# Expert tiles of the first four chunks between the scan and the last routing, and ring slots refilled with weights one at a time

## The edit

The sequences are scanned one after the other instead of by turns. The lists of the first four chunks are loaded in the last chunk, and from them a first table of nine tiles (`SURE`, the number of full tiles that four chunks hold whatever the routing) is made. These tiles run right behind the scan. The last chunk's layer norm, transpositions, logits, ranks and the second loading of the lists are put between the steps of the first five of them on every engine, and the table of the other 30 tiles is made in step 2. All rings now lie in the upper three quarters of W2; the 24 slots are refilled one by one as the last items leave them, and W1 and the first quarter of W2 are loaded in 20 pieces between the loads of C in the first chunks. W1 of the first tile is copied by ACT, both transposed tiles share one PSUM range, and the running counts are made by a scan instead of one addition for each tile.

```diff
+SURE = -(-(BATCHES[0][1] * TC - E * (P - 1)) // P)
+HEAD = 12
+LATE = (("xnr0", NQ - 1), ("xnr1", NQ - 1), ("route", NQ - 1), ("rank", NQ - 1), ("lists", 1))
...
-        ring_at = (E // 2) * KH * D
-        late_at = (E // 2) * H
+        ring_at = (E // 4) * KH * D
...
-        hps = [WW[:, 0:1024], YY[:, :]]
-        xTps = [bank[2], bank[3]]
+        hps = [WW[:, 0:1024], WW[:, 1024:2048]]
+        xTps = YY[:, 0:D]
...
+                    if q == NQ - 1 and n == 13:
+                        load_lists(0)
+                    if 0 <= N * q + n - NB < 20:
+                        load_weights(N * q + n - NB)
...
+            def refill_rings():
+                end = ITEMS * NQ
+                for g in range(end - 2 * NHC, end + 4):
+                    if g == end - NA - 3:
+                        eng.wait_ge(s_wv, end)
+                        eng.dma_start(b2_sb[:, 0:band_at], b2[:, 0:band_at]).then_inc(s_b2, 16)
+                    if end - NA <= g < end:
+                        eng.wait_ge(s_h, g + 1)
+                        refill(AT + g % NA)
+                    if g < end and g % KD and g // KD + NB >= N * NQ and CT + g // KD % NB < RINGS:
+                        wait(eng, s_hc, vector_before(g + 1))
+                        wait(eng, s_Cs, pool_before(g + 1))
+                        refill(CT + g // KD % NB)
+                    if g < end and pooled(g) and pool_before(g) + NH >= POOL_BEFORE[-1]:
+                        eng.wait_ge(s_hcp, pool_before(g) + 1)
+                        refill(HB + pool_before(g) % NH)
+                    if 0 <= g - 4 - (end - NHC):
+                        eng.wait_ge(s_y, g - 4 + 1)
+                        refill(HC + (g - 4) % NHC)
...
             for q in range(NQ):
                 chunk(q)
-            store_rows(NQ - 1, B - 1, NC - 1)
-            eng.wait_ge(s_y, ITEMS * NQ)
-            eng.wait_ge(s_hl, POOL_BEFORE[-1] // KD - 1)
-            eng.dma_start(w1_sb[:, 1, late_at:], w1[:, 1, late_at:]).then_inc(s_w, 16)
-            eng.dma_start(w2_sb[:, ring_at:], w2[:, ring_at:]).then_inc(s_w2b, 16)
-            eng.dma_start(b2_sb[:, :], b2).then_inc(s_b2, 16)
-            eng.wait_ge(s_scat, 16 * TI * NQ)
-            eng.dma_start(lists_in.rearrange("p (a c) -> p a c", c=P),
-                          lists.rearrange("(a p c) o -> p a (c o)", p=P, c=P)).then_inc(s_lists, 16)
+            refill_rings()
+            store_rows(NQ - 1)
+            load_lists(1)
...
# POOL, last chunk, and its steps of the tiles
+                    if last and n > 12:
+                        gather(n - 13, n - 13, 0)
+                        b1_copy(n - 13, n - 13)
...
+                if isinstance(t, int) and t == 0:
+                    rstd(1, NQ)
+                if isinstance(t, int) and t < 3:
+                    if t == 0:
+                        eng.wait_ge(s_lists, 16)
+                    enlist(1, range(16 + 4 * t, 20 + 4 * t))
                 put(t, u)
+                if isinstance(t, int) and t == 2:
+                    enlist(2, range(28, NT))
...
# PE
+            fill("turn", 0)
...
             def outputs(t, u):
+                if isinstance(t, int) and t == 0:
+                    eng.wait_ge(s_w2a, 16 * 4)
+                    eng.wait_ge(s_w2b, 16 * RINGS)
...
-            keep_busy(48)
-            eng.wait_ge(s_table, 1)
-            turn_x(0, 0, 0)
             hidden(0, 0)
-            turn_x(1, 1, 0)
-            eng.wait_ge(s_w2a, 16)
-            eng.wait_ge(s_w2b, 16)
+            for g in range(ITEMS * NQ - 4, ITEMS * NQ):
+                add_y(g)
             def step(t, u, r):
...
+                if isinstance(t, int) and t == 1:
+                    fill("xnr1", NQ - 1)
                 outputs(t, u)
+                if isinstance(t, int) and t == 0:
+                    fill("xnr0", NQ - 1)
+                if isinstance(t, int) and t == 1:
+                    fill("route", NQ - 1)
+                if isinstance(t, int) and t == 2:
+                    fill("rank", NQ - 1)
+                if isinstance(t, int) and t == 4:
+                    fill("lists", 1)
...
# DVE, last chunk, and its steps of the tiles
+                    if last and (j, gap) == (10, 1):
+                        first_table()
                     if last and (j, gap) == (26, 0):
+                        keep_ids(0)
+                    if last and (j, gap) == (27, 0):
                         choose(1, ("u01", 7))
+                    if last and (j, gap) == (30, 1):
+                        eng.wait_ge(s_full, HOP["turn", 0] + 1)
+                        eng.tensor_copy(z[0][:, :], spot("turn", 0)).then_inc(s_xT, 2)
...
                 finish(t, u, r)
+                if isinstance(t, int) and t == 1:
+                    logits(NQ - 1)
+                if isinstance(t, int) and t == 2:
+                    place_tokens(2)
+                    last_table()
+                if isinstance(t, int) and t == 4:
+                    keep_ids(1)
```

More of the change, by code:

```diff
@@ L34 @@
 NT = NQ * TI
+KEPT = [m // N % NC < NC - 1 for m in range(N * NQ)]
+KEPT_POOL = [0, *accumulate(k and POOLED[KD * m] for m, k in enumerate(KEPT))]
+KEPT_VECTOR = [0, *accumulate(k and not POOLED[KD * m] for m, k in enumerate(KEPT))]
+POOL_PAIRS = [m for m in range(N * NQ) if POOLED[KD * m]]
 BAND = P + 1
@@ L88 @@
         READ[_hop] = ("lg", _q + 1)
+    elif _name == "lists":
+        READ[_hop] = ("ids", _q + 1)
+    elif _name == "turn":
+        READ[_hop] = ("xT", 2)
     elif _name == "rank":
@@ L125, in expert_tiles @@
 def expert_tiles(eng, step):
-    for u in range(4):
-        step(u, u, 0)
-    with eng.Fori(1, MT // 4) as r:
+    for t in range(HEAD):
+        step(t, t % 4, t // 4)
+    with eng.Fori(HEAD // 4, MT // 4) as r:
         for u in range(4):
@@ L182, in ring @@
             return w2_sb[:, a:a + TC]
[L184 to L188, removed]
+        HB, HC, AT, CT = 0, NH, NH + NHC, NH + NHC + NA
+        A = [ring(AT + i) for i in range(NA)]
+        hb = [ring(HB + i) for i in range(NH)]
+        hc = [ring(HC + i) for i in range(NHC)]
+        RINGS = (E * KH * D - ring_at) // TC
+        CbX = sb("CbX", [P, (CT + NB - RINGS) * TC])
+        Cb = [ring(CT + i) if CT + i < RINGS else CbX[:, (CT + i - RINGS) * TC:(CT + i - RINGS + 1) * TC]
+              for i in range(NB)]
         def hb_of(g):
@@ L196, in last_of_pair @@
             return w2_sb[:, a:a + KD * TC].rearrange("p (h t) -> p h t", h=KD)[:, :, TC - 1]
-        Csb = [sb(f"Csb{i}", [P, TC]) for i in range(NCS)]
+        Csbs = sb("Csb", [P, NCS * TC])
+        Csb = [Csbs[:, i * TC:(i + 1) * TC] for i in range(NCS)]
         bands = [b2_sb[:, i * TI * BAND:(i + 1) * TI * BAND].rearrange("p (i t) -> p i t", t=BAND)
@@ L237, in build @@
         onehot = sb("onehot", [P, 4 * TI, E], BF16)
-        run = sb("run", [P, NT + 1, E])
+        runs = [stx[:, 0:E * (LEVELS + 1)]] + [sb(f"run{a}", [P, E * ((b - a) * TI + 1)])[:, :]
+                                               for a, b in BATCHES[1:]]
+        run = [r.rearrange("p (e k) -> p e k", e=E) for r in runs]
         slotu = sb("slotu", [P, NT], U32)
@@ L242, in build @@
         xT = [z[0][:, 0:D], z[0][:, D:2 * D]]
-        w1c = [[xnTs, xins[1]], [xins[0], xnrTs]]
-        yo = [mag[:, i * D:(i + 1) * D] for i in range(4)]
-        mrow = [row[:, i, :] for i in range(4)]
+        w1c = [[xnTs[:, :], xins[0][:, :]], [xins[1][:, :], Csbs[:, 0:H]]]
+        yo = [CbX[:, i * D:(i + 1) * D] for i in range(4)]
+        mrow = [bcds[:, :], mag[:, 0:2 * D], mag[:, 2 * D:4 * D], Csbs[:, H:H + 2 * D]]
         b1c = [sb(f"b1c{i}", [P, KH]) for i in range(4)]
@@ L250, in build @@
         ntok = col("tri", 24, 24 + E)
+        early = col("tri", 120, 120 + E)
         red = col("tri", 32, 33)
@@ L342, in build @@
         s_xT = sem("xT_copied")
+        s_w1c0 = sem("w1_of_first_tile_copied")
         s_w1c = sem("w1_copied")
@@ new lines, in load_lists, with refill @@
+            def load_lists(i):
+                eng.wait_ge(s_scat, 16 * TI * (BATCHES[0][1], NQ)[i])
+                if i:
+                    wait_read(eng, "lists", i - 1)
+                eng.dma_start(lists_in.rearrange("p (a c) -> p a c", c=P),
+                              lists.rearrange("(a p c) o -> p a (c o)", p=P, c=P)).then_inc(s_lists, 16)
+            def refill(i):
+                a = ring_at + i * TC
+                eng.dma_start(w2_sb[:, a:a + TC], w2[:, a:a + TC]).then_inc(s_w2b, 16)
@@ L429, in _ @@
             eng.memset(ones_bf[:, :], 1.0).then_inc(s_pconst, 1)
-            for b in range(B):
-                eng.memset(hlast[b][:, :], 0.0).then_inc(s_pconst, 1)
             eng.memset(cbrow[:, :, N:N + 1], 1.0).then_inc(s_pconst, 1)
             eng.memset(farf, FAR).then_inc(s_far, 1)
-            eng.wait_ge(s_pconst, 7)
+            eng.wait_ge(s_pconst, 5)
             own = {"n": 0}
@@ L532, in emit @@
                         rstd(1, q)
[L533 to L548, removed]
```

(148 more changed lines are left out.)

202 lines of the change are left out of this document (120 added, 82 removed).

## The program it belongs to

```python
def _selective_scan(A_bar, B_bar, C):            # D = 256 channels, N = 16 states
    def step(h, inputs):
        a_t, b_t, c_t = inputs
        h = a_t * h + b_t
        return (h, jnp.einsum('bdn,bn->bd', h, c_t))
    ...

def _L0_attn_ref(x, W_B, W_C, W_dt1, W_dt2, b_dt2, log_A, D_skip):   # x: 2 x 2048 x 256
    B_t, C_t = x @ W_B.T, x @ W_C.T
    dt = softplus((x @ W_dt1.T) @ W_dt2.T + b_dt2)
    A = -jnp.exp(log_A)
    A_bar = jnp.exp(dt[..., None] * A)
    B_bar = (A_bar - 1.0) / (A + 1e-08) * x[..., None] * B_t[:, :, None, :]
    return _selective_scan(A_bar, B_bar, C_t) + D_skip * x

def _L0_ffn_ref(x, Wr, br, W1, b1, W2, b2):      # E = 8 experts, hidden H = 1024
    selected = argmax(softmax(x @ Wr + br))      # one expert for each token
    for e in range(8):
        y = gelu(x @ W1[e] + b1[e]) @ W2[e] + b2[e]
        out = jnp.where((selected == e)[..., None], y, out)
    return out

x = x + _L0_attn_ref(_layernorm(x), ...)
x = x + _L0_ffn_ref(_layernorm(x), ...)
```

## The kernel as it stood

| | before |
|---|---|
| median of 3 runs | 905.6 us (904.29 to 907.56) |
| the profiled execution | 904.39 us, its span in the trace 902.6 us |
| PE busy | 762.4 us, 84% of the span |
| DVE, POOL, ACT busy | 553.4, 532.7, 455.9 us |
| mean granted clock of PE | 0.915 of full speed |
| moved by DMA | 82.26 MB, mean 91 GB/s |

### One profiled run, no edit

One profiled execution on the slowest core, in us unless ns is written; L12 is line 12 of the kernel. 1 busy time (PEld: TensorE's weight loads), 2 busy tenths in 40 slices (PEclk: granted clock), 3 DMA queues, 4 the chain that ended last, 5 costly groups with the idle time before them and its releaser, 6 DMA issues. The chain is left out here.

```text
span 902.6 us, 17310 instructions
## 1 busy us (share of the span) xinstructions
PE 762.4 (84%) x5560; PEld 703.8 (78%) x5561; DVE 553.4 (61%) x892; ACT 455.9 (51%) x939; POOL 532.7 (59%) x677
## 2 busy tenths in 40 slices
PE   3898999998998999877996942059999999999993
PEld 1787889898897888866895942059999999999993
DVE  7686898897988979876877863013333433333330
ACT  4646787787786877744764621003333333333331
POOL 3586798797987988765885974022333333333321
PEclk9888999999999999986997975559999999999997
DMA  8295232243332332321431309830111111111100
GB/s 272 81 397 211 94 120 85 69 131 105 107 106 72 118 107 90 99 71 36 126 76 36 95 0 144 188 93 24 54 54 48 42 46 55 49 42 46 42 13 1
DMA packets 38336, 82.26 MB, mean 91 GB/s; under 512 B 5624, under 2 KB 13693, under 8 KB 37504
## 3 DMA queue, kind: packets, MB, share of 16 engines
q1 hardware_dynamic: 31824, 58.36, 23.3%
q0 software_dynamic: 6016, 12.61, 4.7%
q10 hardware_dynamic: 432, 10.49, 2.8%
HBM read 70.28 MB, written 13.91 MB: 93 GB/s over the span
## 5 line engine op out<-in xcount | busy, mean ns | idle before, releaser
L506 POOL TENSOR_TENSOR w_sb<-w_sb,Csb 128x512 f32<-128x512 f32 x182 | 231.9, 1274 | 91.0 <-DVE w_sb L993 78.9
L826 PE MATMUL WW<-b_sb,xin 128*128 128x129 f32 (+1 forms) x1536 | 219.0, 290 | 44.8 <-DVE w_sb L1012 29.1
L826 PEld LDWEIGHTS WW<-b_sb,xin 128*128 128x128 f32 x1536 | 199.0, 202 | 71.8 <-issue 31.8
L993 DVE TENSOR_TENSOR_SCAN w_sb<-WW,hlast,w_sb 128x512 f32<-128x512 f32 x182 | 227.0, 1271 | 11.0 <-PE WW L826 5.8
L663 ACT ACTIVATE w_sb<-dt,negA 128x512 f32<-128x512 f32 x256 | 176.7, 711 | 40.9 <-PE misc L790 17.6
L917 PE MATMUL misc<-w_sb,dt 128*128 x624 | 141.0, 379 | 0.0
L844 PE MATMUL YY<-sm,w_sb 128*128 128x128 f32 x1024 | 138.6, 281 | 0.0
L917 PEld LDWEIGHTS misc<-w_sb,dt 128*128 128x128 f32 x624 | 115.6, 190 | 14.1
L739 ACT ACTIVATE dt<-WW,b1c 128x128 f32<-128x128 f32 x160 | 45.6, 368 | 151.9 <-PE WW L906 151.9
L844 PEld LDWEIGHTS YY<-sm,w_sb 128*128 128x128 f32 x1024 | 121.7, 146 | 0.0
L568 POOL DMA_INDIRECT y_out<-mag,gcol x39 | 45.3, 1162 | 104.6 <-DVE mag L1242 104.6
(11 more groups left out here) (140 smaller groups left out, 1023.8 us busy)
## 6 DMA issues: line engine op xcount, KB each, us to landing
w_sb<-c_rows SPq DMA_DIRECT2D x86, 256.0 KB
Cb<-c_rows SPq DMA_DIRECT2D x42, 256.0 KB
w_sb<-w_in ACTq DMA_DIRECT2D x2, 4096.0 KB, 21.4
token_rows<-row SPq DMA_DIRECT2D x8, 1024.0 KB
xin<-x_in SPq DMA_DIRECT2D x8, 512.0 KB, 4.0
w_sb<-w_in SPq DMA_DIRECT2D x1, 4096.0 KB, 49.0
w_sb<-x_in SPq DMA_DIRECT2D x7, 512.0 KB, 8.6
w_sb<-w_in ACTq DMA_DIRECT2D x1, 2048.0 KB, 20.0
```

The source lines that it names most:

```text
L506: eng.tensor_tensor(hc[g % NHC], hb_of(g), Csb[i % NCS][:, :], ALU.mult).then_inc(s_hcp, 1)
L826: mm = eng.matmul(bank_of_w[:, i * P:i * P + width], x_rows[:, i, h * P:(h + 1) * P], bands[m % NR][:, i, 0:width], start=(i == 0), stop=( ...
L993: eng.tensor_tensor_scan(hb_of(g) if pooled(g) else bank[g % NW], bank[g % NW], A[g % NA], hlast[q % B][:, h * N + n:h * N + n + 1], ALU.a ...
```

## On the chip

Faster: a run takes 4.7% less time than it did.

| | before | after |
|---|---|---|
| median | 906.58 us (4 runs, 904.29 to 908.88) | 863.75 us (4 runs, 862.33 to 866.27) |
| the profiled execution, its span | 904.39 us, 902.6 us | 866.27 us, 864.5 us |
| first `outputs` of a tile begins | 614.26 us | 534.39 us |
| from there to the end of the span | 288.3 us | 330.1 us |
| mean granted clock of PE | 0.915 | 0.944 |

The ratio after to before is 0.9531, 95% interval 0.9494 to 0.9567: faster. The first outputs begin 79.9 us sooner, and 41.8 us of that are given back behind them; the difference, 38.1 us, is that of the two spans.

The account below looks back on a forecast made before the run. No engine bounds the gap behind the scan; the W2 refill then holds the first outputs. 52 us won less about 7 and 9 us given back is net 36 us: likeliest 870 us, range 848 to 892 us.

Parts of the forecast that it names:

- no engine bounds this stretch: Between the last add_y at 531.2 us and the first outputs near 614.3 us, nothing is bound by an engine.
- nine tiles known early would run in it: The change lets nine tiles run in the gap between the scan's last add_y and the first outputs before.
- the refill of W2 would hold the first outputs until 562 us: Behind the scan, refilling all 24 W2 slots holds the first outputs until near 562 instead of 614 us: 52 us won.
- 526.8 + 29 + 4: Last make_w at 526.8 us, about 29 us for 5.6 MB behind it, 4 us more for the last chunk.
- The rate, 4096 KB in 21.4 us: Rate of the early weight loads, applied to the 5.6 MB of W2 slots and b2: about 29 us.
- 16 us would be given back: Behind the first outputs: about 7 us of PE routing work and 9 us of waits and lower clock; net 36 us.
- 7 us of TensorE's own routing work: Last chunk's transpositions, logits, ranks and lists inside the tiles' sequence cost PE about 7 us, 3.6 us of it logits.
- 9 us of waits at it and of a lower clock: PE waits at the routing fills, plus a lower granted clock behind the wait for weights, estimated at 9 us.
- something that may slow the refills: POOL's listing again runs beside the W2 refills, so their slowing to the 49.0 us load's rate is in part likely.
- The forecast for the slower side: Refills only as fast as 4096 KB in 49.0 us take 67 us; slower by over 0.3% given 0.07.
- The 917 us named for it: Kernel's end, near 917 us, if slow refills eat up all 52 us won and the fills are added.
- the 52 us won: First outputs begin near 562 us instead of 614 us, a gain of 52 us.

## Afterwards

### Why the time came out as forecast though two of its terms did not

The main cause of the 43 us: before, TensorE stood nearly still for 71.7 us between the last addition of the scan (531.2 us) and the first expert tile, because the last four chunks' tokens had to be written into the lists by 16 indirect DMAs, while the remaining weights were loading beside them. The first tile's row in the chain of waits before:

```profile
602.97 6.44 PE WW L906 x32
```

The change starts tiles for which the lists are already known. When the kernel before began the second product of its first tile (614.3 us), the changed one was 4.3 us into that of its sixth; five tiles of 7.25 us and 4.3 us are 40.5 us, against 38.1 us between the two spans. Not all of this is due to the tiles: the last make_w ended 14.8 us sooner, for a reason that stays open (below). Counted from there, the five tiles in the wait bring about 26 us: the sixth tile's outputs began 98.0 us behind the last make_w, those of the first tile before 87.5 us, and five tiles of 7.25 us less the 10.5 us between the two are 25.8 us. That the listing was what held the first tile is shown by the kernel before without these 16 DMAs: 868.6 us instead of 905.8 us. No run held the early tiles back in the changed kernel with all else kept, so their own share rests on this count from the two traces.

Point by point:

- That no engine bounds this stretch: right. That nine tiles known early would run in it: right in kind, but when the kernel before began its first outputs, five tiles of the changed one were through theirs, not nine.
- That the refill of W2 would hold the first outputs until 562 us (its own terms, 526.8 + 29 + 4, add up to 560): wrong by 28 us; they began at 534.4 us and waited 1.6 us for the gelu, not for weights. The term was mis-sized in two ways. The rate, 4096 KB in 21.4 us, is the middle of two landing times, 12.9 and 30.0 us, and these two transfers and a third, 10 MB together, were sharing the DMA engines, so it was no rate of the engines: the page before has 397 GB/s in that slice of its second part, and the refill ran at 357 to 396 GB/s from 516 to 524 us. Behind the last make_w it took about 20 us instead of 29 us, and its last slot was issued only at 529.1 us, when the last add_y had ended (529.0 us). And the refill began earlier, as the last make_w ended at 512.0 us instead of 526.8 us. That the scan would end sooner was not in the sum at all.
- The refill slot by slot brings a small part of the gain. With the refill in one transfer behind the scan the first outputs came 14 us later and the kernel took 871.3 us, 7.5 us more.
- That 16 us would be given back, 7 us of TensorE's own routing work and 9 us of waits at it and of a lower clock: wrong; it was 41.8 us (330.1 us from the first outputs to the end instead of 288.3 us). The routing work was the small part, 0.6 + 0.6 + 1.85 + 0.4 + 0.4 us, about 3.8 us, for transpositions, logits, ranks and lists; the logits took 1.85 us at a granted clock of 1.00, where the forecast took 3.56 us from a row at 0.50. The waits fell at the transpositions of tiles 4, 5 and 6, 5.94 + 8.92 + 12.45 = 27.3 us, for gathers that POOL could not issue sooner: the scatter that frees the buffer lay behind four list DMAs and landed after 11.5 us, where the median of the trace's scatters is 2.7 us. Behind each wait PE ran slowly; the next outputs took 6.28, 4.94 and 5.96 us instead of 3.62 us, 6.3 us more in all, with a granted clock of 0.70 from 566 to 603 us. These three are 37.4 of the 41.8 us.
- The listing was named in the forecast only as something that may slow the refills. It is the cost itself: the changed kernel without the late list DMAs took 830.8 us, 33 us less, and gave back 7.4 us instead of 41.8 us. Setting the scatters ahead of the list DMAs won 9 us (854.6 us), because the gathers then stood behind them instead, 12.1 and 14.1 us from issue to use. The Trainium skill, "DMA: Bandwidth & Descriptors", section "SWDGE vs HWDGE vs iDMA", says that only one queue is allocated for the DMAs that GpSimd issues. The traces agree: whichever of gather and scatter is issued directly behind the list DMAs takes 11 to 14 us from its issue, and the median of all scatters is 2.7 us.
- The forecast for the slower side, a refill as slow as the 4096 KB in 49.0 us before, did not come about: those 49.0 us were the listing's doing. Without the listing, the kernel before landed the same transfer in 20.3 us. In the changed kernel the refill is over by 532 us and the first late list DMA is issued at 535.4 us, so the two don't meet. The 917 us named for it do not follow from its terms either: 67 us of refill are 38 us more than 29 us, which leaves 14 of the 52 us won, and 870 + 38 gives 908 us.

So the total, 870 us forecast and 863.75 us measured, was met by luck, through two errors of 28 and 26 us that cancel: more was won at the start and more was given back.

How the list DMAs hold a scatter is open. Ahead of the landing at 572.35 us of the scatter issued at 560.69 us, the trace records next to no DMA traffic (the last three columns are granted clock, DMA share, GB/s), so it does not wait for bytes that the records show:

```profile
563.00:572.00 9.00, 5.38 (x41) 4.84 (x39) 6.28 (x27) 2.28 (x8) 0.00 (x0) 0.88 0.01 1
```

Open too is why the scan's last make_w came 14.8 us sooner. It scatters from trace to trace: with the code up to there unchanged it ended at 520.7 and 522.9 us in two other traces of the kernel before, and at 508.7 and 512.1 us in two of the changed one, so 9 to 18 us sooner. The first chunk ended 9.2 us sooner. With the early weights in three transfers instead of 20 pieces it ended 5.4 us later than in the changed kernel, but the first outputs began no later and the time, 867.5 us, can't be told apart. The order of the sequences was not tried by itself.

### What to carry to other kernels

Work moved into a wait meets whatever the wait was for: here the tiles hid part of the listing, but their gathers and scatters are issued by POOL like the list DMAs, so ask of each early task which queues the late task still fills, and count its DMAs there. A landing time in a profile is a rate only if the transfer had the engines to itself; add up what was in flight before dividing. Where two streams overlap in a wait, take away each in turn: the kernel before took 37 us less without its 16 list DMAs and 26 us less with little of its late weights. Both savings hold time by which the two streams slow each other, so they need not add up, and neither alone is the price of the wait.

### What the runs showed of the hardware

In the kernel before, small indirect writes and large loads slowed each other, though the 16 list DMAs, 128 entries of 4 bytes each, carry 8 KB in all. From the first issue until the lists could be loaded these DMAs took 59.8 us beside 7 MB of weights and 39.2 us with little of them; one 4096 KB load took 49.0 us beside the list DMAs and 20.3 us without them. With the refill in pieces beside it, at 357 to 396 GB/s, a gather took 6.93 us; it took 3.44 us where the refill came later in one transfer. A scatter issued behind four list DMAs landed after 11.5 us, in a stretch in which the trace shows the DMA engines 1% busy.
